# A four-layer graph kernel: third layer mixed ahead of its weights, second layer's statistics from row totals and squares, new orders

**Profiler page.** How to read it: one execution, slowest core, us unless ns; L and a number is a source line. 1 busy time by engine, 2 the same in 40 slices (tenths; PEclk the granted TensorE clock), 3 DMA queues, 4 the chain that set the end, 5 groups by cost and what they waited for, 6 DMA issues and landing times.

```text
span 90.0 us, 1808 instructions; the slowest of 8 cores (88.5 to 90.0 us)
## 1 busy us (share of the span) xinstructions
PE 84.5 (94%) x586; PEld 77.6 (86%) x586; DVE 62.7 (70%) x247; ACT 60.2 (67%) x191; POOL 52.4 (58%) x100
## 2 busy tenths in 40 slices
PE   5999999789999999999999999999999999899960
PEld 4888998679999988897999899998999998799750
DVE  0137998396996988947669935749569285983890
ACT  5001773759889774276197548999999997999200
POOL 0058877644989677699830395742953915179300
PEclk9999999999999999999999999999999999999999
DMA  0999979897000000000000000000000000000354
GB/s 15 272 223 284 271 122 235 290 282 267 35 0 0 7 7 0 0 0 0 0 0 0 7 0 0 0 0 0 0 4 7 0 0 4 0 0 0 122 174 171
DMA packets 4293, 6.29 MB, mean 70 GB/s; under 512 B 438, under 2 KB 2748, under 8 KB 4284
## 3 DMA queue, kind: packets, MB, share of 16 engines
q1 hardware_dynamic: 4284, 6.19, 24.7%
HBM read 5.14 MB, written 1.05 MB: 69 GB/s over the span
## 4 chain that ended last, share of the span: by engine, by line
PE 70%; DMA 13%; DVE 8%; POOL 3%; SPq 1%; issue 1%; DVEq 1%; ACT 0%; POOLq 0%
PE psum L66 41%; DMA w_value<-value_in 9%; PE psum L1129 7%; DMA x<-x_in 4%; PE psum L1244 3%; PE psum L1189 3%; PE psum L1183 3%; PE psum L1194 2%; PE psum L1229 2%; DVE row_terms L1897 1%; PE psum L1264 1%; PE psum L1260 1%; PE psum L1214 1%; PE psum L1240 1%; PE psum L1249 1%
## 5 line engine op out<-in xcount | busy, mean ns | idle before, releaser
L66 PE MATMUL psum<-w_hi,h_hi 128*128 128x258 f32 (+4 forms) x84 | 26.3, 331 | 0.0
L66 PE MATMUL psum<-w_lo,h_hi 128*128 128x258 f32 (+4 forms) x84 | 24.8, 312 | 0.0
L66 PE MATMUL psum<-w_hi,h_lo 128*128 128x258 f32 (+4 forms) x84 | 19.3, 329 | 0.0
L66 PEld LDWEIGHTS psum<-w_hi,h_hi 128*128 128x128 f32 x84 | 15.9, 189 | 0.8 <-issue 0.3
L66 PEld LDWEIGHTS psum<-w_lo,h_hi 128*128 128x128 f32 x84 | 15.9, 189 | 0.5
L66 PEld LDWEIGHTS psum<-w_hi,h_lo 128*128 128x128 f32 x84 | 12.6, 190 | 0.3
L483 POOL TENSOR_SCALAR normed<-x,negtotal 128x256 f32<-128x256 f32 x8 | 3.9, 500 | 7.8 <-ACT negtotal L738 7.8
L1135 PE MATMUL psum<-ones_r 128*128 128x512 f32 x16 | 6.3, 549 | 1.0 <-DVE ones_r L1687 1.0
L491 POOL TENSOR_SCALAR normed<-x,negtotal 128x256 f32<-128x256 f32 x8 | 3.8, 480 | 5.4 <-ACT negtotal L746 5.4
L1135 PEld LDWEIGHTS psum<-ones_r 128*128 128x128 f32 x16 | 4.4, 280 | 2.0 <-DVE ones_r L1687 1.0
L1731 DVE BATCH_NORM_STATS2 stats<-x 128x6 f32<-128x256 f32 x8 | 3.2, 406 | 3.2 <-DMA x<-x_in 3.2
(11 more groups left out here) (185 smaller groups left out, 267.3 us busy)
## 6 DMA issues: line engine op xcount, KB each, us to landing
x<-x_in SPq DMA_DIRECT2D x4, 256.0 KB, 5.6
y_out<-y SPq DMA_DIRECT2D x8, 128.0 KB, 1.9
w_all<-weights_in SPq DMA_DIRECT2D x1, 770.0 KB, 10.4
w_all<-weights_in SPq DMA_DIRECT2D x1, 642.0 KB, 8.4
w_setup<-setup_in SPq DMA_DIRECT2D x2, 262.5 KB, 4.4
adjT<-adjT_in SPq DMA_DIRECT2D x4, 128.0 KB, 7.6
attention_rows<-attention_in SPq DMA_DIRECT2D x1, 512.0 KB, 7.2
adj<-adj_in SPq DMA_DIRECT2D x4, 128.0 KB, 7.8
```

Of the source, the lines that this page charges most:

```text
L66: last = pe.matmul(out, a, b, start=(start and n == 0), stop=(stop and n == len(steps) - 1), skip_group_check=seeded)
```

**Timings so far.**

| | us |
|---|---|
| time, median of 3 runs | 91.45 (91.41 to 91.72) |
| the profiled execution's own time | 91.75 |
| its span, first to last instruction, slowest core (7) | 90.0 |
| spans of the eight cores | 88.5 to 90.0 |
| TensorE busy in the span | 84.5 (94%), 586 matmuls |
| VectorE busy | 62.7 (70%), 247 instructions |
| ScalarE busy | 60.2 (67%), 191 instructions |
| GpSimd busy | 52.4 (58%), 100 instructions |
| TensorE's share of the chain that ended last | 70% |

**Computes.**

```python
h = jnp.maximum(_layernorm(x, axis=-1), 0.0)
x = x + _L0_gnn_ref(h, adj, ...)      # attention: adj * exp(q k^T), rows divided by their sums, times values
h = jnp.maximum(_layernorm(x, axis=-1), 0.0)
x = x + _L1_gnn_ref(h, adj, ...)      # transition matrix from adj, three hops, relu
h = jnp.maximum(_layernorm(x, axis=-1), 0.0)
x = x + _L2_gnn_ref(h, adj, ...)
h = jnp.maximum(_layernorm(x, axis=-1), 0.0)
x = x + _L3_gnn_ref(h, adj, ...)      # softmax over nodes of sum((q k^T) * adj), times values

def _L2_gnn_ref(hidden_state, adjacent_matrix, W, a):
    Wh = jnp.einsum('bsi,io->bso', hidden_state, W)
    Wh1 = Wh @ a[:OUT_F, :]
    Wh2 = Wh @ a[OUT_F:, :]
    e = Wh1 + jnp.swapaxes(Wh2, 1, 2)
    e = jax.nn.leaky_relu(e, negative_slope=ALPHA)
    attention = jnp.where(adjacent_matrix > 0.5, e, NEG_INF)
    attention = jax.nn.softmax(attention, axis=1)
    h_prime = jnp.einsum('bst,bto->bso', attention, Wh)
    return jax.nn.elu(h_prime)
```

**Change tried.** Layer 3: `attention @ (clipped @ W)` is computed as `(attention @ clipped) @ W`. GpSimd writes the centred rows clipped at zero; one pair of fp32 products per graph (`gmix2`) multiplies them by the attention and delivers the result already transposed, so the four transposes per pair of `turn2` and the product `mix2` go. The split (`hi2`, `lo2`) is done per graph and comes behind the attention. The row's scale 1/std is folded into the attention weights (`att2`), so `wh_cols` and `wh_out` go from ScalarE. The two scores per node come from VectorE, as dot products of the clipped rows with W·a (`score_col`, 16 calls), where W·a is spread over the partitions by four transposes (`score_turn`), and are scaled after (`score_scaled`). `penalty` and `colrstd3` move from VectorE to GpSimd.

Layer 2: `x1` also sums its row (`total1`), ScalarE squares the centred row with a sum (`square1`), and `stat1`, `aggr1` go from VectorE.

All engines have new call orders and most tiles new PSUM banks. Among them, VectorE normalizes pair 3 (`norm0_0(3)`) ahead of its wait for `value1` and the attention rows, and the queue issues these loads after two GpSimd constants rather than four.

```diff
-                last = pool.tensor_scalar(normed[:, p, j, 0:D], x[:, p, j], float(D), negtotal2[:, p, j:j + 1], ALU.mult, ALU.add)
+                last = pool.tensor_scalar(normed[:, p, j, 0:D], x[:, p, j], negtotal2[:, p, j:j + 1], 0.0, ALU.add, ALU.max)
...
-                last = pool.tensor_scalar(att2[:, p, j], att2[:, p, j], suminv2[:, p, j:j + 1], 1.0, ALU.mult, ALU.mult)
+                last = pool.tensor_scalar(att2[:, p, j], att2[:, p, j], suminv2[:, p, j:j + 1], rstd2[:, p, j:j + 1], ALU.mult, ALU.mult)
...
+            def do_square1(p, j):
+                last = act.activation(y[:, p, j, 0:D], x[:, p, j], ACT.Square, bias=negmean1[:, p, j:j + 1], accum_out=squares1[:, p, j:j + 1])
...
-            def do_hi2(p):
-                last = act.activation(h_hi[:, p], turn2(p), ACT.Relu)
+            def do_hi2(p, j):
+                last = act.activation(h_hi[:, p, :, N * j:N * (j + 1)], gmix2(p)[:, :, N * j:N * (j + 1)], ACT.Copy)
...
-            def do_wh_cols(p, j):
-                last = act.activation(cols2[:, p, :, j], wh(p)[:, j, D:D + 2], ACT.Identity, scale=rstd2[:, p, j:j + 1])
-            def do_wh_out(p, j):
-                last = act.activation(wh_sb[:, p, j], wh(p)[:, j, 0:D], ACT.Identity, scale=rstd2[:, p, j:j + 1])
...
-            def do_turn2(p, j):
+            def do_gmix2(p, j):
                 for c in range(C):
-                    last = pe.transpose(turn2(p)[:, c, N * j:N * (j + 1)], normed[:, p, j, P * c:P * (c + 1)], ident[:, :])
+                    last = pe.matmul(gmix2(p)[:, c, N * j:N * (j + 1)], normed[:, p, j, P * c:P * (c + 1)], att2[:, p, j], start=True, stop=True)
+            def do_score_turn(v):
+                for c in range(C):
+                    last = pe.transpose(score_turn[:, D * v + P * c:D * v + P * (c + 1)], attention_cols[:, 1, c, v:v + 1].broadcast_to([P, P]), ident[:, :])
...
-            def do_mix2(p, j):
-                last = pe.matmul(mix2(p)[:, j], att2[:, p, j], wh_sb[:, p, j], start=True, stop=True)
...
             def do_x1(p, j):
                 last = vec.scalar_tensor_tensor(x[:, p, j], mix0(p)[:, j, 0:D], rowinv0[:, p, j:j + 1], x[:, p, j],
-                                                ALU.mult, ALU.add)
+                                                ALU.mult, ALU.add, accum_out=total1[:, p, j:j + 1])
-            def do_stat1(p, j):
-                last = vec.bn_stats(stats1[:, p, j], x[:, p, j])
-            def do_aggr1(p, j):
-                last = vec.bn_aggr(moments1[:, p, j], stats1[:, p, j])
...
-            def do_lo2(p):
-                last = vec.scalar_tensor_tensor(h_lo[:, p], turn2(p), 0.0, h_hi[:, p].bitcast(F32), ALU.max, ALU.subtract)
+            def do_lo2(p, j):
+                last = vec.tensor_tensor(h_lo[:, p, :, N * j:N * (j + 1)], gmix2(p)[:, :, N * j:N * (j + 1)], h_hi[:, p, :, N * j:N * (j + 1)].bitcast(F32), ALU.subtract)
...
+            def do_score_col(p, v, j):
+                last = vec.scalar_tensor_tensor(col_terms[v][:, p, j], normed[:, p, j, 0:D], 1.0, score_rows[:, v], ALU.mult, ALU.mult,
+                                                accum_out=cols2_sums[:, p, v, j:j + 1])
+            def do_score_scaled(p):
+                last = vec.tensor_tensor(cols2[:, p], cols2_sums[:, p], rstd2[:, p:p + 1].broadcast_to([P, 2, G]), ALU.mult)
```

More of the change, by code:

```diff
@@ L29 @@
 S_WK, S_WQ, S_BQ, S_A1, S_BK, S_BV1, S_A2, S_VB, S_TERMS, S_COLS = 0, 256, 512, 513, 515, 516, 518, 520, 521, 525
[L32 to L54, removed]
+WARM_BANK = 2
+KQW_BANK = 3
+SMALL0_BANK = 6
+VBIAS_BANK = 1
+SCORE_TURN_BANK = 4
+TURN0_BANK = (5, 7, 6, 7)
+TURN1_BANK = (1, 0, 2, 6)
+GMIX2_BANK = (5, 3, 7, 6)
+TURN3_BANK = (7, 3, 7, None)
+KEYQ_BANK = (3, 5, 4, 5)
+SCORE0_BANK = (2, 2, 4, 0)
+SJROW_BANK = (5, 3, 5, 4)
+TRANST_BANK = (1, 5, 7, 4)
+WH1ROW_BANK = (5, 7, 2, 6)
+W3ROW_BANK = (5, 6, 2, None)
+ADJK_BANK = (5, 1, 7, None)
+VAL0_BANK = (0, 3, 6, 2)
+MIX0_BANK = (0, 1, 2, 3)
+HOP2_BANK = (1, 4, 2, 6)
+HOP10_BANK = (6, 0, 2, 0)
+WH_BANK = (6, 3, 4, 4)
+VQK_BANK = (0, 2, 0, 3)
+QK_BANK = (None, None, None, 5)
 TURN3F_BANK = (None, None, None, 4)
 ADJKF_BANK = (None, None, None, 6)
-W3ROWF_BANK = (None, None, None, 6)
-SUM3_BANK = (4, 6, 7, None)
-SUM3F_BANK = (None, None, None, 2)
+W3ROWF_BANK = (None, None, None, 3)
+SUM3_BANK = (4, 7, 5, None)
+SUM3F_BANK = (None, None, None, 5)
 def accumulate(pe, out, terms, start=False, stop=False, seeded=False):
@@ L116, in graph_layers_kernel @@
         adjT, adj = (sb(n, PAIRS, G, N) for n in ("adjT", "adj"))
-        stats0, stats1 = (sb(f"stats{n}", PAIRS, G, 6) for n in range(2))
-        moments0, moments1 = (sb(f"moments{n}", PAIRS, G, 2) for n in range(2))
+        stats0, moments0 = (sb(n, PAIRS, G, k) for n, k in (("stats0", 6), ("moments0", 2)))
+        total1, squares1 = (sb(n, PAIRS, G) for n in ("total1", "squares1"))
         negmean0, negmean1 = (sb(f"negmean{n}", PAIRS, G) for n in range(2))
         vareps0, vareps1 = (sb(f"vareps{n}", PAIRS, G) for n in range(2))
+        vareps2 = sb("vareps2", PAIRS, G)
         rstd0, rstd1, rstd2, rstd3 = (sb(f"rstd{n}", PAIRS, G) for n in range(4))
@@ L166, in graph_layers_kernel @@
         turn1 = by_half(TURN1_BANK)
-        turn2 = by_half(TURN2_BANK)
+        gmix2 = by_half(GMIX2_BANK)
         turn3 = by_half(TURN3_BANK)
@@ L180, in graph_layers_kernel @@
         hop10 = by_bank(HOP10_BANK)
-        wh = by_bank(WH_BANK)
+        wh = by_bank(WH_BANK, D)
+        score_turn = psum[:, SCORE_TURN_BANK]
         vqk = by_bank(VQK_BANK)
@@ L244, in graph_layers_kernel @@
         s_hi2 = sem("hi2")
-        s_wh_cols = sem("wh_cols")
-        s_wh_out = sem("wh_out")
+        s_score_rows = sem("score_rows")
+        s_score_terms = sem("score_terms")
         s_leaky2 = sem("leaky2")
@@ L269, in graph_layers_kernel @@
         s_hop0_t = sem("hop0_t")
-        s_turn2 = sem("turn2")
+        s_gmix2 = sem("gmix2")
         s_wh_lo = sem("wh_lo")
         s_wh1row = sem("wh1row")
-        s_mix2 = sem("mix2")
+        s_score_turn = sem("score_turn")
+        s_score_col = sem("score_col")
+        s_score_scaled = sem("score_scaled")
+        s_vareps2 = sem("vareps2")
         s_turn3 = sem("turn3")
@@ L459, in do_att0_rest, with do_vareps1 @@
                 last.then_inc(s_att0_rest, 1)
[L461 to L467, removed]
+            def do_vareps1(p):
+                last = pool.tensor_scalar(vareps1[:, p], squares1[:, p], 1.0 / D, LN_EPS, ALU.mult, ALU.add)
+                last.then_inc(s_vareps1, 1)
             def do_rstd1(p):
@@ L592, in _ @@
             do_trans(0, 1)
[L593 to L599, removed]
+            pool.wait_ge(s_vareps1, 3)
+            do_rstd1(3)
+            do_penalty(0)
+            pool.wait_ge(s_square1, 8)
+            do_vareps1(2)
+            do_penalty(1)
+            pool.wait_ge(s_vareps1, 4)
             do_rstd1(2)
-            pool.wait_ge(s_rstd1, 3)
+            do_penalty(3)
+            pool.wait_ge(s_rstd1, 4)
             do_norm1(2, 0)
             do_norm1(2, 1)
-            do_rstd1(3)
-            pool.wait_ge(s_rstd1, 4)
-            do_norm1(3, 1)
+            do_norm1(3, 0)
             pool.wait_ge(s_rowinv1, 2)
@@ L609, in _ @@
             do_trans(1, 0)
-            do_norm1(3, 0)
+            do_norm1(3, 1)
             pool.wait_ge(s_negtotal2, 1)
             do_norm2p(0, 0)
-            do_norm2p(0, 1)
+            pool.wait_ge(s_weights_upper, 7)
+            do_lower_wh()
+            pool.wait_ge(s_square2, 2)
+            do_vareps2(0)
+            do_penalty(2)
+            do_norm2p(0, 1)
+            pool.wait_ge(s_vareps2, 1)
+            do_rstd2(0)
+            pool.wait_ge(s_rowinv1, 3)
+            do_trans(2, 0)
+            do_trans(2, 1)
             pool.wait_ge(s_negtotal2, 2)
@@ L616, in _ @@
             do_norm2p(1, 1)
[L617 to L621, removed]
+            pool.wait_ge(s_square2, 4)
+            do_vareps2(1)
+            pool.wait_ge(s_vareps2, 2)
+            do_rstd2(1)
+            pool.wait_ge(s_suminv2, 1)
+            do_att2(0, 0)
+            do_att2(0, 1)
             pool.wait_ge(s_rowinv1, 4)
@@ L659, in _ @@
             do_norm3p(2, 1)
+            pool.wait_ge(s_scaled3, 2)
+            do_out(0)
             pool.wait_ge(s_negtotal3, 4)
@@ L774, in do_elu_exp @@
             def do_elu_exp(p, j):
-                last = act.activation(elu_exp[:, p, j, 0:D], mix2(p)[:, j], ACT.Exp)
+                last = act.activation(elu_exp[:, p, j, 0:D], wh(p)[:, j], ACT.Exp)
                 last.then_inc(s_elu_exp, 1)
@@ L852, in _ @@
             do_exp0(0, 0)
+            do_val0_out(0)
             do_exp0(0, 1)
+            act.wait_ge(s_keyq_lo, 2)
+            do_keyq_out(1)
+            act.wait_ge(s_val0_lo, 4)
+            do_kbias(1)
             act.wait_ge(s_turn0, 6)
             do_hi0(3)
-            act.wait_ge(s_val0_lo, 4)
-            do_kbias(1)
             act.wait_ge(s_att0, 1)
```

(293 more changed lines are left out.)

959 lines of the change are left out of this document (402 added, 557 removed).

**Forecast.** TensorE was taken to bound the kernel where the change acts. From 91.45 us, 1.3 came off for TensorE's work and 0.4 at the start, and 0.5 was added for stalls: 90.25, forecast as 90.2 us, range 88.8 to 92.2.

**Outcome.** Change in run time: +4.9%.

| | before | after |
|---|---|---|
| time, median, us | 91.54 | 96.09 (95.89 to 96.24) |
| ratio, 95% interval | | 1.049 (1.046 to 1.053) |
| profiled execution's own time, us | 91.75 | 96.22 |
| its span, slowest core, us | 90.0 (core 7) | 94.4 (core 2) |
| spans of the eight cores, us | 88.5 to 90.0 | 93.5 to 94.4 |

A forecast was written before the change was run, and what follows sets the result against it.

The forecast's parts named there:

- the allowance for new stalls: Layer 3: VectorE over nine tenths full, `lo2` behind the attention right ahead of a product; 0.5 us of TensorE waiting.
- TensorE's own saving: TensorE, on the chain from 19 to 76 us: dropped transposes, changed mixes and added `score_turn` leave 1.3 us less.
- the mix at equal cost: Layer 3 on TensorE: 8 `mix2` products (1.7 us) become 16 `gmix2`, priced like transposes of 128 columns, 1.8 us.
- the tail: End of the kernel: the tail of pair 3 was to keep its length.
- The start: TensorE idle 0.9 us between 12 and 20; pair 3's normalization ahead of the `value1` wait wins 0.4 us.
- the strongest other side: VectorE bounds 50 to 80 us, some 3 us beyond slack shows: 93 us; slower by over 0.5% had chance 0.24.

The follow-up runs named there:

- run 424: Not a follow-up run: TensorE "had run 424 matmul records" up to `turn3` of pair 0 with both slow forms taken out; no time of its own.
- run 438: Not a follow-up run: the 438 matmul records TensorE had run up to the same point in the kernel before; no time of its own.

**Why the prediction was wrong: GpSimd was left out of the sum.**

**The step that failed** is the allowance for new stalls, given as 0.5 us of waiting for VectorE. It was mis-sized because the load on GpSimd was never priced: the forecast of 90.2 us counted TensorE, ScalarE and VectorE, and moved work to GpSimd as if it were free. Measured were 96.1 us; TensorE stood idle 3.3 us more between 40 and 80 us than before. Of the 5.9 us between forecast and result 3.4 came back when GpSimd's two slow forms were taken out. What is left is 1.1 us over the kernel before, where 1.2 us under it were forecast; the parts below go into that.

**The main cause** of the 4.5 us is two forms of call that are slow on GpSimd. Its centred rows for layer 3 were a multiply and an add at 0.50 us a call, and became an add and a max at 1.24 us; the mask penalty, 0.285 us a call on VectorE, takes 1.10 us on GpSimd. That is 10 us more on one engine in 35 us of the kernel. GpSimd was 9.8 of 10 us busy from 40 to 50, the second layer's last rows and then the third layer's rows came late, and TensorE, idle for 0.3 us between 40 and 80 before, was idle for 3.6. Shown by runs: with the clip left out, so that the same call is add and multiply, the kernel took 94.2 us; with the penalty back on VectorE 94.7; with both 92.7. Together they give back 3.4 of the 4.5 us.

**TensorE's own saving** was forecast as 1.3 us: 16 transposes of 0.11 us dropped, the mix at equal cost, four transposes of 0.11 added. The transposes were priced rightly; the four added ones took 0.44 us together in the variant with both slow forms out. The mixes were priced at half of what they cost, old and new alike. The row of 0.87 us for "four" old mixes holds the two of one pair of graphs, since each of these fp32 products leaves two records. The eight old calls are the 16 records of the first row (kernel before), the sixteen new ones the 32 of the second (kernel after):

```profile
L1244 PE MATMUL psum<-h,leaky 128*128 128x256 f32 x16 | 4.6, 387 | 0.0
L1252 PE MATMUL psum<-leaky,normed 128*128 128x128 f32 x32 | 4.6, 284 | 0.0
...
78.22 1.04 PE psum L1252 x8
```

So the eight old mixes added some 3.5 us and not 1.7. The new ones were priced like transposes, 0.44 us for a pair's four; the last row, from the chain of waits of the kernel after, has them at 1.04, and in the chains of the variants another pair's four have 0.89. That both prices were half of the true ones let the difference come out nearly right, at zero forecast and 0.02 to 0.17 us a pair measured. This was luck.

With both slow forms taken out, layer 4's first transposes (`turn3` of pair 0) started 1.4 us earlier than in the kernel before. That isn't the saving: up to there TensorE had run 424 matmul records where it had run 438, since layer 3's weight products now come behind the attention, and they follow later. Between the `turn3` of pair 0 and that of pair 2 the kernel before had 82 records and the best variant (clip left out, penalty on VectorE, weight split moved) 99, and the stretch grew from 12.1 to 14.5 us. From the `turn3` of pair 2 to the end it is 13.0 us before, 13.1 after and 12.9 in the best variant: the tail kept its length, as forecast. No variant ended before the old kernel, so the saving of TensorE's work showed in none of the times.

**The start**: 0.4 us was to be won between 12 and 20 us, from TensorE's 0.88 us of idle time while VectorE stood behind a load. That idle time was one core's: on the other seven it was 0.01 to 0.06 us. The page shows the slowest core of one execution. After the change the slowest core idled 0.4 us there, and 0.5 us more before 12 us. Nothing was won. No run isolated the start.

**VectorE**: the forecast had it filled to over nine tenths from 60 to 80, and the strongest other side was VectorE as the bound, 93 us. It was 9.0 and 7.5 of 10. The score sums, VectorE's 16 added dot products, do cost in the kernel as changed (cut to an eighth of their columns they gave 1.3 us), but with GpSimd's slow forms and the weight split out of the way the same cut gave nothing (92.44 against 92.42 us). In the chain of waits of the kernel after they stand behind GpSimd's rows, which they read, and VectorE's calls of the attention stand behind them. So the direction of the other side was right and its engine wasn't.

**A wait that no term held**: one VectorE call that adds the penalty to the scores (`masked2`), 0.29 us, took 1.78 because GpSimd was in a 1.84 us split of weights when it began. With the split moved away the kernel took 0.26 us less (92.42 against 92.68), and the split then held another of VectorE's calls (0.41 us) for 1.46. The Trainium skill, page "SBUF — State Buffer", section "SBUF: two separate sides", says that a VectorE call with two SBUF inputs and a GpSimd call that reads SBUF take one shared port in turn, each for its whole length. By that rule, the traces agree: both calls that were held read two SBUF tensors, and both ended within 0.3 us of GpSimd's call.

**What stays open**: with the clip left out, the penalty on VectorE and the split moved, 92.42 us are still 0.8 over the kernel before, and TensorE's saving is missing on top. ScalarE's squares of layer 3's statistics are in the chain there, 0.50 us a call where they took 0.42 before; since the rows that GpSimd writes are now to be clipped, they read `x` with a bias per partition. And TensorE is idle 0.9 us between the `turn3` of pairs 0 and 2, where it had no gap before. Whether this is the order, the squares or the split that now stands behind the attention was not tried. Layer 2's statistics on ScalarE were not undone by themselves; until the second layer's transposes of pair 2 (`turn1`) the variants stand within 0.2 us of the kernel before, which leaves them little room.

**What to carry to other kernels.**

Price every call on every engine that a change touches, by a row with the same operation and not just the same shape: on GpSimd swapping the second operation of a call from multiply to max more than doubled it. An engine that isn't on the chain of waits has slack that can be read off (GpSimd waited 7.8 us ahead of these very calls before); compare the added time with that slack stretch by stretch. And check on all cores that an idle time which is to be won isn't one core's.

**What the runs showed of the hardware.**

- GpSimd's `tensor_scalar` over 128x256 fp32 from SBUF took 0.50 us on average as multiply-add or add-multiply, 1.14 to 1.40 us as add-max and 1.07 to 1.16 as compare-multiply. The add-max call at 48.17 us took 1.16 us while VectorE ran, until the last 0.2 us of it, only calls with one SBUF input, so this isn't a wait for VectorE. The Trainium skill, "GPSIMD Engine Reference", section "Engine selection", calls one-input elementwise work on GpSimd roughly line-rate; for max and compare the measured 4.5 and 4.2 ns a column (medians of whole calls over 256 columns), against 2.0 for multiply-add, decide otherwise.
- VectorE's compare-multiply over the same tile took 0.285 us, so the move to GpSimd costs a factor of 3.8.
- ScalarE's square with a sum took 0.504 us with a per-partition bias and 0.418 without one, at 256 and 257 columns. The Trainium skill, "ScalarE: Activation LUTs", section "What ACT_TABLE_LOAD costs", gives some 93 ns for each such per-partition operand; the trace's 86 ns agree.
- TensorE's fp32 transposes of 128 columns added 0.11 us each. An fp32 product that isn't a transpose left two records in the profile and added 0.22 us over 128 columns (0.89 for four in a row) and 0.43 over 256 (0.87 for two).
